# Where a node's edges begin and end: a two-level search in the sorted destination list in place of a count of degrees by one-hot products

### What does this kernel compute?

```python
edge_index = jnp.stack([src, dst])                  # dst is sorted
e_feat = jnp.concatenate([x[src], x[dst], edge_attr], axis=-1)
v = relu(e_feat @ W1 + b1) @ W2 + b2
x = layernorm(x + maximum(segment_max(v, dst), x))
for W, att_s, att_d, bias, slope in layers:         # three of them
    h = x @ W.T
    logits = leaky_relu(a_s[src] + a_d[dst], slope)
    ex = exp(logits - segment_max(logits, dst)[dst])
    x = segment_sum(ex / denom[dst] * h[src], dst) + bias   # elu, clip between layers
out = layernorm(x_before + x)
```

### Which lines change?

For 99 node boundaries per partition, the place in the sorted list is now found by search. The last destination of each run of 57 edges (57 runs per partition) is a coarse list. TensorE multiplies a 0/1 matrix (which partitions begin at or before the node) with the differences of that list between neighbouring partitions, which picks the list of the right partition; VectorE counts how many entries the node has passed. That names a run of 57 destinations, which GpSimd gathers from a copy of the list in DRAM (99 gathers), and VectorE counts again inside it. The one-hots, the count and the running sum are gone. The 98 scatters now follow the second block's fetch instead of the fourteenth's. Loads of edge features wait until the positions are there, as the search uses their memory.

```diff
-    OH = 16
-    OHN = COLS // OH
-    OHT = COLS - OHN * OH
+    W = 57
+    NV = NCOL + 1
+    SG = 8
+    NG = -(-NV // SG)
+    BIG = 16384.0
...
-    EARLY = 14
+    EARLY = 2
...
+    dst_d = nc.dram_tensor("dst_d", (P, W * W), F32, kind="Internal").ap()
...
-        OHB = OH * (P + NCOL)
-        onehot = [ringg[:, ZW + k * OHB // 2:ZW + (k + 1) * OHB // 2].bitcast(BF16) for k in range(2)]
-        oh_hi = [o[:, 0:OH * P].rearrange("p (j n) -> p j n", n=P) for o in onehot]
-        oh_lo = [o[:, OH * P:OHB].rearrange("p (j n) -> p j n", n=NCOL) for o in onehot]
-
+        ranges_i = ring0[:, 9672:9672 + SG * P].bitcast(I32)
+        nodes_i = ring0[:, 10696:10696 + NV].bitcast(I32)
+        ranges = ring0[:, 0:SG * P].rearrange("p (c q) -> p c q", q=P)
+        above = [ring0[:, (1 + i) * SG * P:(2 + i) * SG * P].rearrange("p (c q) -> p c q", q=P) for i in range(2)]
+        passed = ring0[:, 3072:3072 + SG * W].rearrange("p (c w) -> p c w", w=W)
+        coarse, coarse_up, rises = (ring0[:, 3528 + i * 64:3528 + i * 64 + W + 2] for i in range(3))
+        nodes = ring0[:, 3720:3720 + NV]
+        chunk = ring0[:, 3824:3824 + NG * SG]
+        bases = ring0[:, 3928:3928 + 2 * NG * SG].rearrange("p (a c) -> p a c", a=2)
+        fine = ring0[:, 4136:4136 + NV * W].rearrange("p (c w) -> p c w", w=W)
+        beyond = ring0[:, 10800:10800 + W * W - COLS]
...
+            sp.wait_ge(s_coarse, 1)
+            sp.dma_start(coarse_up[1:P, :], coarse[0:P - 1, :]).then_inc(s_up, 16)
+            sp.wait_ge(s_dstf, 1)
+            sp.dma_start(dst_d[:, 0:COLS], dst_f[:, :]).then_inc(s_dstd, 16)
+            sp.dma_start(dst_d[:, COLS:W * W], beyond).then_inc(s_dstd, 16)
...
+            sp.wait_ge(s_idx, 1)
             load_whole(0, 0)
...
+            step(pool.iota(row1_i[:, :], pattern=[[1, 1]], base=0, channel_multiplier=W))
+            step(pool.iota(ranges_i, pattern=[[1, SG], [NCOL, P]], base=-1, channel_multiplier=0))
+            step(pool.iota(nodes_i, pattern=[[1, NV]], base=-1, channel_multiplier=NCOL))
...
+            pool.wait_ge(s_rows, 1)
+            pool.wait_ge(s_dstd, 32)
+            for c in range(NV):
+                gather_one(fine[:, c, :], dst_d.rearrange("p (i w) -> (p i) w", w=W), fine_i[:, c:c + 1], s_fine)
             fetch(1, CB, CB, 1, 16 * CB, None, CB)
...
-            rounds(1, EARLY // 2)
             pool.wait_ge(s_x, 48)
             pool.wait_ge(s_idx, 1)
...
-            def count(m, k, n, first=False, final=False):
-                pe.wait_ge(s_oh, m)
-                for j in range(n):
-                    last = pe.matmul(count_ps, oh_hi[k][:, j, :], oh_lo[k][:, j, :],
-                                     start=first and j == 0, stop=final and j == n - 1, skip_group_check=True)
-                last.then_inc(s_cnt, 1)
-
-            count(1, 0, OH, first=True)
-            count(2, 1, OH)
-            with pe.Fori(1, OHN // 2) as r:
-                for k in range(2):
-                    count(r * 2 + (k + 1), k, OH)
-            for m in range(OHN - OHN % 2, OHN):
-                count(m + 1, m % 2, OH)
-            count(OHN + 1, OHN % 2, OHT, final=True)
-            pe.wait_ge(s_tot, 1)
-            pe.matmul(before_ps, upper[:, :], tot[:, :], start=True, stop=True).then_inc(s_bef, 1)
-
+            pe.wait_ge(s_rises, 1)
+            for g in range(NG):
+                n = min(SG, NV - g * SG)
+                pe.wait_ge(s_above, g + 1)
+                if g >= 2:
+                    pe.wait_ge(s_chunk, g - 1)
+                for c in range(n):
+                    last = pe.matmul(coarse_ps[g % 2][:, c, :], above[g % 2][:, c, :], rises, start=True, stop=True)
+                last.then_inc(s_found, 1)
...
+            mark(dve.memset(coarse_up, 0.0))
+            mark(dve.tensor_copy(coarse[:, 0:W - 1], dst_f[:, W - 1:(W - 1) * W:W]))
+            mark(dve.memset(coarse[:, W - 1:W], BIG))
+            mark(dve.tensor_copy(coarse[:, W:W + 1], row0_i[:, :]))
+            link(dve.tensor_copy(coarse[:, W + 1:W + 2], row1_i[:, :]))
+            dve.engine_nop().then_inc(s_coarse, 1)
+            link(dve.memset(beyond, BIG))
+            dve.engine_nop().then_inc(s_dstf, 1)
+            mark(dve.tensor_copy(dst0_i[:, :], dst_f[:, 0:1]))
+            mark(dve.tensor_copy(ranges.rearrange("p c q -> p (c q)"), ranges_i))
+            link(dve.tensor_copy(nodes, nodes_i))
+
+            def reach(g):
+                n = min(SG, NV - g * SG)
+                ts(above[g % 2][:, 0:n, :], ranges[:, 0:n, :], float(g * SG), prev_f[:, :], ALU.add,
+                   ALU.is_ge).then_inc(s_above, 1)
+
+            reach(0)
+            reach(1)
+            dve.wait_ge(s_up, 16)
+            tt(rises, coarse, coarse_up, ALU.subtract).then_inc(s_rises, 1)
+            for g in range(NG):
+                n = min(SG, NV - g * SG)
+                c0 = g * SG
+                dve.wait_ge(s_found, g + 1)
+                link(tt(passed[:, 0:n, :], coarse_ps[g % 2][:, 0:n, 0:W],
+                        nodes[:, c0:c0 + n].unsqueeze(2).broadcast_to([P, n, W]), ALU.is_le))
+                mark(dve.reduce_sum(chunk[:, c0:c0 + n], passed[:, 0:n, :], X))
+                link(dve.tensor_copy(bases[:, :, c0:c0 + n].rearrange("p a c -> p c a"),
+                                     coarse_ps[g % 2][:, 0:n, W:W + 2]))
+                dve.engine_nop().then_inc(s_chunk, 1)
+                if g + 2 < NG:
+                    reach(g + 2)
+            link(tt(bases[:, 1, 0:NV], bases[:, 1, 0:NV], chunk[:, 0:NV], ALU.add))
+            dve.tensor_copy(fine_i[:, :], bases[:, 1, 0:NV]).then_inc(s_rows, 1)
+            link(stt(cum[:, :], chunk[:, 0:NV], float(W), bases[:, 0, 0:NV], ALU.mult, ALU.add))
...
-            digit(hi_f, lo_f, dst_f[:, :], link)
-            def onehots(m, k, j0, n, wait):
-                if wait is not None:
-                    dve.wait_ge(s_cnt, wait)
-                dve.tensor_copy(digits[:, 0, 0:n], hi_f[:, bass.ds(j0, n)])
-                dve.tensor_copy(digits[:, 1, 0:n], lo_f[:, bass.ds(j0, n)]).then_inc(s_ohd, 1)
-                dve.wait_ge(s_ohd, m)
-                for d, (rows, values) in enumerate(((oh_hi[k], P), (oh_lo[k], NCOL))):
-                    last = tt(rows[:, 0:n, :], iota_b[:, 0:values].unsqueeze(1).broadcast_to([P, n, values]),
-                              digits[:, d, 0:n].unsqueeze(2).broadcast_to([P, n, values]), ALU.is_equal)
-                last.then_inc(s_oh, 1)
-                dve.wait_ge(s_oh, m)
-
-            onehots(1, 0, 0, OH, None)
-            onehots(2, 1, OH, OH, None)
-            with dve.Fori(1, OHN // 2) as r:
-                for k in range(2):
-                    onehots(r * 2 + (k + 1), k, r * (2 * OH) + k * OH, OH, r * 2 + (k - 1))
-            for m in range(OHN - OHN % 2, OHN + 1):
-                onehots(m + 1, m % 2, m * OH, OH if m < OHN else OHT, m - 1)
...
-            dve.wait_ge(s_cnt, OHN + 1)
-            link(dve.tensor_copy(deg[:, :], count_ps))
-            link(dve.tensor_tensor_scan(cum[:, :], onesn[:, :], deg[:, :], 0.0, ALU.mult, ALU.add))
-            dve.tensor_copy(tot[:, :], cum[:, NCOL - 1:NCOL]).then_inc(s_tot, 1)
-            mark(ts(has[:, :], deg[:, :], 0.5, None, ALU.is_gt))
-            link(dve.tensor_copy(spare[:, :], spare_i[:, :]))
-            link(ts(pen[:, :], has[:, :], -1.0, -LOW, ALU.add, ALU.mult))
-            dve.wait_ge(s_bef, 1)
-            link(dve.tensor_copy(before[:, :], before_ps))
-            link(ts(cum[:, :], cum[:, :], before[:, 0:1], None, ALU.add))
-            link(tt(nt[:, 0, :], cum[:, :], deg[:, :], ALU.subtract))
-            link(tt(nt[:, 0, :], nt[:, 0, :], spare[:, :], ALU.subtract))
-            link(tt(nt[:, 0, :], nt[:, 0, :], has[:, :], ALU.mult))
-            link(tt(nt[:, 0, :], nt[:, 0, :], spare[:, :], ALU.add))
-            mark(dve.tensor_copy(start_i[:, :], nt[:, 0, :]))
-            link(ts(nt[:, 1, :], cum[:, :], -1.0, 0.0, ALU.add, ALU.max))
-            link(dve.tensor_copy(end_i[:, :], nt[:, 1, :]))
-
-
             link(tt(same[:, 1:COLS], dst_f[:, 1:COLS], dst_f[:, 0:COLS - 1], ALU.is_equal))
             ts(reset[:, :], same[:, :], -1.0, -LOW, ALU.add, ALU.mult).then_inc(s_mask, 1)
             dve.wait_ge(s_mask, 1)
@@ -1216,8 +1230,29 @@
             link(dve.tensor_copy(pt[:, 2:3], row0_i[:, :]))
             link(tt(pt[:, 1:2], pt[:, 1:2], pt[:, 2:3], ALU.add))
             link(ts(pt[:, 1:2], pt[:, 1:2], -1.0, None, ALU.add))
-            dve.tensor_copy(fe_i[:, :], pt[:, 1:2]).then_inc(s_idx, 1)
-
+            link(dve.tensor_copy(fe_i[:, :], pt[:, 1:2]))
+            link(dve.tensor_copy(spare[:, :], spare_i[:, :]))
+
+            dve.wait_ge(s_fine, 16 * NV)
+            third = NV // 3
+            for c0 in range(0, NV, third):
+                link(tt(counted[:, c0:c0 + third, :], fine[:, c0:c0 + third, :],
+                        nodes[:, c0:c0 + third].unsqueeze(2).broadcast_to([P, third, W]), ALU.is_le))
```

(74 more changed lines are left out.)

### What did one profiled run look like?

One profiled execution on the slowest core, in us unless ns is written; L12 is line 12 of the kernel. 1 busy time (PEld: TensorE's weight loads), 2 busy tenths in 40 slices (PEclk: granted clock), 3 DMA queues, 4 the chain that ended last, 5 costly groups with the idle time before them and its releaser, 6 DMA issues. The chain is left out here.

```text
span 14883.7 us, 165360 instructions
## 1 busy us (share of the span) xinstructions
PE 11073.9 (74%) x50956; PEld 8963.4 (60%) x50956; DVE 9203.5 (62%) x25485; ACT 3262.6 (22%) x3225; POOL 11364.2 (76%) x11112
## 2 busy tenths in 40 slices
PE   2320299996544599999995699999994699999993
PEld 2210155554322487887874578777884587888783
DVE  8960134333222477777775577777775577777775
ACT  0000033332221122222221122222221122222221
POOL 8887777777776777777777777777777777777776
PEclk9999955555555799999997899999997899999997
DMA  5011255554342122222222122222222122222221
GB/s 176 13 37 27 44 112 109 106 113 90 73 83 60 27 46 46 47 50 46 46 46 40 26 47 50 46 46 46 45 46 40 31 46 46 46 46 49 47 46 34
DMA packets 617124, 824.08 MB, mean 55 GB/s; under 512 B 276107, under 2 KB 504251, under 8 KB 577405
## 3 DMA queue, kind: packets, MB, share of 16 engines
q1 hardware_dynamic: 217115, 520.21, 12.6%
q0 software_dynamic: 358896, 243.86, 12.5%
q10 hardware_dynamic: 40688, 56.23, 1.1%
HBM read 465.03 MB, written 354.44 MB: 55 GB/s over the span
## 5 line engine op out<-in xcount | busy, mean ns | idle before, releaser
L895 PE MATMUL psum<-parts,onehot_t 128*128 128x476 f32 x37800 | 8462.9, 386 | 881.1 <-ACT onehot_t L1013 880.8
L672 POOL DMA_INDIRECT ringg<-table_d,index x6969 | 7018.0, 1007 | 2124.1 <-issue 2108.8
L895 PEld LDWEIGHTS psum<-parts,onehot_t 128*128 128x128 f32 x37800 | 7255.6, 193 | 2087.9 <-ACT onehot_t L1013 995.6
L672 POOL DMA_INDIRECT nd_all<-in_x,index x3223 | 3497.6, 1085 | 975.7 <-issue 964.9
L1013 ACT ACTIVATE onehot_t<-onehot_b 128x1792 fp32r<-128x1792 bf16 x1350 | 2299.3, 1703 | 5605.5 <-PE psum L895 3234.9
L1415 DVE TENSOR_SCALAR onehot_b<-keyb,iota_key 128x256 bf16<-128x256 f16 x9450 | 2000.6, 293 | 0.1
L817 PE MATMUL psum<-ident,ring 128*96 128x128 f32 x3224 | 802.4, 404 | 1335.9 <-DVE ring L1251 743.3
L1438 DVE TENSOR_TENSOR xt_sb<-psum,h_sb 128x952 f32<-128x952 f32 x1350 | 1527.6, 1132 | 319.3 <-PE psum L895 305.3
L1446 DVE TENSOR_REDUCE ringg<-xt_sb 128x68 f32<-128x952 f32 x1350 | 1529.5, 1133 | 0.3
L817 PEld LDWEIGHTS psum<-ident,ring 128*96 128x96 f32 x3224 | 617.8, 215 | 1390.9 <-issue 1252.7
L1505 DVE TENSOR_TENSOR_SCAN ringg<-ex,sumc,ringg 128x64 f32<-128x64 f32 (+1 forms) x5202 | 1371.4, 329 | 5.4
(11 more groups left out here) (206 smaller groups left out, 3139.9 us busy)
## 6 DMA issues: line engine op xcount, KB each, us to landing
scan_d<-ringg SPq DMA_DIRECT2D x150, 1152.0 KB, 4.8
ringg<-table_d,index POOLq DMA_INDIRECT x6969
keyb<-keys_d SPq DMA_DIRECT2D x150, 576.0 KB
xd_d<-ringg ACTq DMA_DIRECT2D x1, 51568.0 KB, 152.2
nd_all<-in_x,index POOLq DMA_INDIRECT x3223
xs_d<-nd_all POOLq DMA_DIRECT2D x50, 1024.0 KB, 4.2
ringg<-xd_d SPq DMA_DIRECT2D x50, 1024.0 KB
ring<-xs_d SPq DMA_DIRECT2D x50, 1024.0 KB
```

The lines of the kernel that those rows point to most:

```text
L672: pool.indirect_dma_start(out=rows, out_offset=None, in_=table, in_offset=bass.IndirectOffsetOnAxis(ap=index, axis=0)).then_inc(signal, 16)
L895: last = pe.matmul(sel_ps[i % RS][:, t, :], onehot_t[:, (k0 + i) % RT, c, t * P:(t + 1) * P], parts[:, part, c * C1 * FG:(c + 1) * C1 * FG ...
```

### How long did it take before?

| | |
|---|---|
| Median of three runs | 14899.77 us (14871.06 to 14916.42) |
| Profiled execution | 14885.43 us, span 14883.7 us |
| PE busy | 11073.9 us (74%) |
| DVE busy | 9203.5 us (62%) |
| ACT busy | 3262.6 us (22%) |
| POOL busy | 11364.2 us (76%), 11112 instructions |

### What was expected?

GpSimd's row of gathers was taken to set the first stage's end, TensorE and VectorE being faster. Terms: -427 + 124 + 35 + 15 = -253 us; forecast 14635 us, range 14560 to 14720.

### Did it help?

Change in run time: -2.2%.

The kernel took 14564.8 us (median of four runs, 14534.3 to 14579.3) against 14894.4 us before: a ratio of 0.9776, 95% interval 0.9754 to 0.9799, or 330 us less.

A forecast was written before the change was run, and what follows sets the result against it.

The forecast's parts named there:

- The relief: First stage: without the one-hot comparisons, GpSimd issues 80 instead of 44 gathers per 100 us for about 950 us, saving 427 us.
- The added gathers: The search's 99 gathers of chunks on GpSimd's queue, at 1.25 us each, add 124 us.
- The search's own slowdown: Coarse search in 13 groups, estimated at 60 to 100 us: GpSimd partly held up or awaiting row numbers, costing 35 us.
- GpSimd's rate beside the block work: While blocks are worked on, a gather takes 1.27 against 1.24 us, which takes back another 15 us.
- What follows the gathers: Everything after the first stage's gathers was taken to shift unchanged.
- The early start: Blocks start at about 500 instead of 1700 us, two waiting instead of fourteen; GpSimd's pace allows it.

### Why was the prediction right, and where its sum was off?

**The main cause.** The change made the kernel 330 us faster (14894.4 to 14564.8 us) because it took away 404 VectorE comparisons with both inputs in SBUF, which had held GpSimd's gathers at 44 in 100 us for about 940 us. GpSimd issues one indirect DMA after the other through the whole first stage and sets its end. Without the comparisons it issues 80 in 100 us, and the same 3223 gathers of `x[src]` took 4046.2 us instead of 4473.3 us of its time. With the comparisons alone put back, results unused, the kernel took 15161.1 us; with comparisons of the same size and length that read one input from PSUM, 14579.5 us.

**The relief: right, the reading behind it too narrow.** The forecast took 427 us off for the gathers, some 950 us at 80 instead of 44 in 100 us; the trace shows 427.1 us. So close a match is in part luck: the comparisons ran for 938 us, the gathers were slow already from 35.6 us on, and the 427.1 us are what is left after about 5 us lost beside the search. The forecast ascribed the slow rate to bf16 comparisons. It does not need bf16: f32 comparisons of the same size with two SBUF inputs gave 38 and 39 gathers in 100 us and 15112.3 us (one run). With one input in PSUM, also f32 and also 2.29 us long, there were 80. The Trainium skill, "SBUF — State Buffer", section "Who interferes with whom", states that a DVE instruction with two SBUF inputs contends with a GpSimd instruction that reads SBUF, and that one with at most one SBUF input, outside certain modes, does not. By that rule the reductions and PSUM comparisons should leave the gathers, which read their row numbers from SBUF, at full speed, and the trace agrees: 0.94 us each beside them, 2.23 us beside a comparison of two SBUF tensors. The same section says that a probe saw `tensor_copy` stall a DMA but not `tensor_tensor`; for these indirect DMAs the measurement decides, and `tensor_tensor` stalls them.

**Why the rate was just 44.** A comparison lets about one gather through: before, 404 comparisons ran from 46.5 to about 985 us, 43 in 100 us, beside 44 gathers. With the comparisons put back and slightly longer (404 in 1068 us, 38 in 100 us) the gathers went at 36 to 39. The timelines show how. A gather that begins beside a comparison ends 0.8 us after it (a comparison from 701.71 to 704.00 us, a gather from 702.58 to 704.81 us). The next gather begins 0.3 us later, at 705.12 us, and by then the next comparison has been running since 704.24 us.

**The added gathers: right.** The 99 gathers that the search needs were put at 124 us; they took 93.4 us busy and 30.2 us idle, 123.6 us.

**The search's own slowdown: mis-sized.** The forecast kept 35 us for GpSimd being held up or waiting in the coarse search, the 13 rounds in which TensorE picks a partition's list and VectorE counts in it. The row numbers of the search were ready at 93.9 us, and GpSimd came to them at 128.8 us: no wait. The comparisons in these rounds read one input from PSUM, and gathers beside them took 0.94 to 0.95 us. From 49.3 to 94.4 us 34 gathers were issued, some of them 1.03 to 1.31 us long, which adds up to a loss of 2.7 us. The fine count behind it, put at 12 us of VectorE, took 12.45 us; two gathers of 1.75 and 1.85 us and an index copy of 0.84 us beside it lost another 2.3 us. So 5 us stand in place of the 35.

**GpSimd's rate beside the block work: misread.** The forecast took 15 us for a rate of 1.27 against 1.24 us for one gather. In 400 us windows the kernel before has 317 gathers both while VectorE idles (1000 to 1400 us) and while the blocks are worked on (2000 to 2400 us), so the difference came mostly from windows of unlike length. The term is nil. What is left of it goes the other way: from 2000 to 4000 us there were 1575 gathers before and 1584 after, and the stores of fetched blocks, waits included, took 49.4 us before and 36.0 us after, 13.4 us less.

**What follows the gathers: taken as unchanged, and it was not.** The last wait of the stage, for the last blocks' results, grew from 44.1 to 63.4 us. In the last blocks TensorE, idle just before, had a granted clock of 0.50 (the level of 1.2 GHz) after the change, 84 matmuls in 20 us; before it had 0.80 and 0.97 there, 106 and 108 matmuls. With the early start taken back the clock was 1.00 and the wait 43.9 us. But the kernels with bf16 or PSUM comparisons put back start the blocks late as well and had 0.50 and 63.6 and 63.4 us, so the early start is not the cause, which stays open.

**The early start: right.** That TensorE starts on the blocks 1.2 ms earlier was forecast to be neither gain nor loss, as TensorE needs less time per block than GpSimd. With the scatters put back behind the fourteenth block, TensorE began on the blocks at 1450.0 us instead of 482.7 us, and the kernel took 14545.2 us, a ratio of 0.9781 against 0.9776.

**The sum.** The stage's end moved by 298 us: the gather that joins the partitions' results started at 4443.0 instead of 4740.9 us. That is -427.1 + 123.6 = -303.5 us from the two terms that were right, -13.4 us at the stores and +19 us in the last wait. The two mis-sized terms, 35 and 15 us, had made the forecast's sum -253. The profiled spans differ by 313 us; the other 15 us are from the attention layers' gathers, which the change does not touch (16.4 us less, and no run shows why). The medians' 330 us has an interval of some 30 us on either side, which holds 303. For these reasons the time fell at the lower edge of the range (14560 to 14720 us). The number forecast, 14635 us, is 12 us under what its own sum gives from 14900 us, and no reason was given for that.

### What carries over to other kernels?

Where GpSimd issues indirect DMAs on the critical path, look at what VectorE runs beside them, not at how busy it is: compare a gather's duration beside each kind of VectorE instruction. Here two-input instructions of 2.29 us, back to back and with both operands in SBUF, slowed the queue to about one DMA per instruction; instructions of the same size and length with an operand in PSUM, or a reduction, cost it nothing. A one-input f32 `tensor_scalar` from SBUF to SBUF does hold a gather back (below). The search was worth its 99 further DMAs on the bounding queue, 124 us against 427 us, and an engine's freed time is not the gain to count: the 404 comparisons took 804 us of VectorE. In the attention layers the 6969 gathers still average 1005 ns against 944 ns undisturbed, an estimated 423 us in all; which instructions hold them up there was not tested.

### What did the runs show that was not expected?

- Moving one 128 x 128 operand of 404 comparisons from PSUM to SBUF cost 533 us (14579.5 to 15112.3 us), with VectorE's own durations unchanged at 2.29 us.
- Scatters are held back as gathers are: 98 of them took 2334 ns each beside the comparisons, 969 ns otherwise.
- A `tensor_scalar` with one input in SBUF holds a gather back too. After the change one of 1.90 us stands alone beside a gather of 2.45 us, and the reduction of 3.51 us behind it leaves the gathers at 0.94 us:

```profile
100.86 1.90 DVE L1228 TENSOR_SCALAR digit_f<-dst_f 128x3223 f32<-128x3223 f32 x1
101.12 2.45 POOL L696 DMA_INDIRECT nd_all<-in_x,index  x1 [0.30 <-issue]
102.79 3.51 DVE L1229 TENSOR_REDUCE pt<-digit_f 128x1 f32<-128x3223 f32 x1
103.87 0.94 POOL L696 DMA_INDIRECT nd_all<-in_x,index  x1 [0.30 <-issue]
105.12 0.94 POOL L696 DMA_INDIRECT nd_all<-in_x,index  x1 [0.30 <-issue]
```

Shorter ones do the same for their length: in the coarse search a `tensor_scalar` of 0.75 us (54.99 us) stands beside a gather of 1.03 us (55.52 us), which ends 0.8 us after it. Before the change, four of 1.84 us and a two-input instruction of 3.52 us stood beside three gathers of 3.40 to 3.94 us. No run varied the `tensor_scalar` itself.
